# One written order per phase: a fused attention and mixture-of-experts block whose five engines get an order of their own for start, slot and end

### Which function is being tuned?

```
xn  = layernorm(x)
out = x + attention_block(xn) + ffn_block(xn)

attention_block(xn):
  q, k, v = split(xn @ w_qkv.T)
  att = softmax(q @ k.T * 128**-0.5)
  y = einsum('bqk,bvd->bqd', att, v)
  return layernorm(xn + y @ w_fc.T + b_fc) * gamma + beta

ffn_block(xn):
  h = rms(xn, n1_w);  q, k = rms(heads(h @ wq.T)), rms(heads(h @ wk.T));  v = heads(h @ wv.T)   # 16 heads of 8
  ao = causal_softmax(q k * 8**-0.5) @ v @ wo.T, its first 32 columns 0
  x1 = xn + ao;  xf = rms(x1, n2_w)
  wts = softmax(xf @ gate_w.T), the best 2 of 4, renormalised
  o0 = gelu(xf @ e0_up) @ e0_down;   o1 = silu(xf @ w1) * (xf @ w2) @ e1_down
  o2 = gelu(gelu(gelu(xf @ l1) @ l2) @ l3) @ l4;   o3 = gelu(gelu(xf @ down) @ up) @ out
  return x1 + sum(wts[e] * o[e]), the sum's first 32 columns 0
```

### What was edited?

It does five things.

1. `slot(t)` now runs only for t = 3 to 7. Ahead of it every engine has a list `ramp()` and behind it a list `drain()`, in which every step stands with its batch number. The slot's own order is new on every engine. The down layers of a batch now come one slot earlier (t-3), and L1, E1A and D3 two slots after the load (t-2).
2. `BANK_FILLS` becomes three tables, one for each phase, and most fills change bank: among others PV0 and PV1 go to `a`, PV3 to `odd`, XT and QKV0 to `even`, E0, E1B, S00 and Q0T to `pv`.
3. The root on VectorE has nine instructions instead of twelve: the halving goes into the guess, and one Newton step and one cubic step take the place of three Newton steps.
4. The gate on VectorE: the logits are read from PSUM directly (`logits_copy` goes), the not-a-number test needs no instruction of its own, the comparison of the four experts takes one instruction instead of four and the ties two small ones instead of two.
5. Waits are added for reuses that the old order made safe by itself (for example `pv_turn` waits for the `ao` of the batch before, `a0_softmax` for the other bank's read), GpSimd's constants are made in another order, and SyncE's loads and stores too: `load_acc(t-1)` now stands behind `store(t-3)`.

```diff
-BANK_FILLS = {
-    "a": (("QKV1", 1), ("Q0T", 1), ("S00", 2), ("S01", 2), ("FC", 2), ("QKT", 1), ("XT", 0), ("QKV0", 0)),
...
+SLOT_FILLS = {
+    "a": (("QKT", 1), ("U3", 3), ("PV0", 1), ("S01", 1), ("PV1", 1), ("E1A", 2),),
+    "pv": (("E0", 3), ("S00", 1), ("E1B", 3), ("Q0T", 0), ("GATE", 2), ("FC", 1), ("PV2", 1),),
+    "even": (("XT", 0), ("QKV0", 0), ("L2", 3), ("L3", 3), ("DN0", 3), ("L1", 2),),
+    "odd": (("QKV1", 0), ("PV3", 2), ("WO", 2), ("XFT", 2), ("DN1", 3), ("D3", 2),),
+}
...
+            def slot(t):                        # SyncE
+                load_x(t + 1)
                 store(t - 3)
+                load_acc(t - 1)
...
+            def slot(t):                        # TensorE, complete
+                x_turn(t)
+                up_layer(t - 3, "E0", e0uT)
+                qkv_project(t, 0)
+                qk_turn(t - 1)
+                qkv_project(t, 1)
+                square_layer(t - 3, "L2", l2T, l1_h, "L1")
+                a0_scores(t - 1, 0)
+                weigh_v(t - 2, 3)
+                find_maxima(t - 1)
+                scores(t - 1, 0)
+                square_layer(t - 3, "L3", l3T, l2_h, "L2")
+                up_layer(t - 3, "E1B", e1T[:, HID:])
+                e3_up_layer(t - 3)
+                wo_project(t - 2)
+                scores(t - 1, 1)
+                weigh_v(t - 1, 0)
+                down(t - 3, 0)
+                q0_project(t)
+                xf_turn(t - 2)
+                a0_scores(t - 1, 1)
+                scores(t - 1, 2)
+                gate(t - 2)
+                down(t - 3, 1)
+                weigh_v(t - 1, 1)
+                scores(t - 1, 3)
+                up_layer(t - 2, "L1", l1T)
+                fc_row(t - 1)
+                up_layer(t - 2, "E1A", e1T[:, 0:HID])
+                weigh_v(t - 1, 2)
+                up_layer(t - 2, "D3", e3dT)
...
+                a0_max(t - 1, 1)                # VectorE, the last part of its slot
+                ln_normalise(t + 1)
+                rsqrt_input(t)
+                gate_finite(t - 2)
...
+                down(t - 3, 0, 1)
+                newton_error(t)
+                down(t - 3, 1, 0)
...
+                h0_norm(t - 2)
+                down(t - 3, 1, 1)
+                down(t - 3, 1, 2)
+                down(t - 3, 1, 3)
                 pv_turn(t - 1, 1)
...
-                then(V.tensor_scalar(qk_t[:].bitcast(I32), qk_ms[:].bitcast(I32), 1, None, ALU.logical_shift_right),
...
+                then(V.tensor_scalar(qk_y[:].bitcast(I32), qk_ms[:].bitcast(I32), -0.5, float(RSQRT_SEED), ALU.mult,
+                                     ALU.add), "guess", n)
```

More of the change, by code:

```diff
@@ L17 @@
 MASK_OUT = -1e30
-RSQRT_SEED = 0x5F3759DF
-BANK_FILLS = {
[4 rows of a table removed]
-}
-HEAD_FILLS = ("XT", "QKV0", "QKV1", "Q0T")
-BANK_OF = {fill: bank for bank, fills in BANK_FILLS.items() for fill, _ in fills}
-def fill_ordinals(batches, slots):
-    table, count = {}, dict.fromkeys(BANK_FILLS, 0)
-    def filled(fill, batch):
-        if 0 <= batch < batches and (fill, batch) not in table:
-            table[fill, batch] = count[BANK_OF[fill]]
-            count[BANK_OF[fill]] += 1
-    for fill in HEAD_FILLS:
-        filled(fill, 0)
-    for t in range(slots):
-        for fills in BANK_FILLS.values():
-            for fill, lag in fills:
-                filled(fill, t - lag)
+RSQRT_SEED = 0x5F1FFFF9
@@ L49, in fill_ordinals @@
+BANK_OF = {fill: bank for bank, fills in SLOT_FILLS.items() for fill, _ in fills}
+def fill_ordinals(batches):
+    table = {}
+    for bank in BANKS:
+        order = list(RAMP_FILLS[bank])
+        for t in range(FIRST_SLOT, LAST_SLOT):
+            order += [(fill, t - lag) for fill, lag in SLOT_FILLS[bank] if 0 <= t - lag < batches]
+        order += DRAIN_FILLS[bank]
+        table.update({filled: k for k, filled in enumerate(order)})
     return table
@@ L251, in store, with ramp, drain @@
                 sp.dma_start(rows_of(out, n), acc[n % 2][:]).then_inc(out_done[n % 2], 16)
-            for t in range(BATCHES + 3):
-                load_x(t)
-                load_acc(t - 2)
-                store(t - 3)
+            def ramp():
+                load_x(2)
+                load_acc(0)
+                load_acc(1)
+                load_x(3)
+            def slot(t):
+                load_x(t + 1)
+                store(t - 3)
+                load_acc(t - 1)
+            def drain():
+                store(5)
+                store(6)
+                load_acc(7)
+                store(7)
+            ramp()
+            for t in range(FIRST_SLOT, LAST_SLOT):
+                slot(t)
+            drain()
             for p in range(2):
@@ L492, in _ @@
+            ramp()
+            for t in range(FIRST_SLOT, LAST_SLOT):
                 slot(t)
+            drain()
         @block.scalar
         def _(act):
-            ahead = 0
             act.dma_start(col_set[:], cols).then_inc(s["cols_in"], 16)
@@ L1173, in _ @@
                 searching = True
-                for t in range(SLOTS):
+                ramp()
+                for t in range(FIRST_SLOT, LAST_SLOT):
                     slot(t)
+                drain()
         @block.tensor
```

926 lines of the change are left out of this document (694 added, 232 removed), and 3 rows, old and new, of the table BANK_FILLS.

### Where does the old version spend its time?

How to read it: one execution, slowest core, us unless ns; L and a number is a source line. 1 busy time by engine, 2 the same in 40 slices (tenths; PEclk the granted TensorE clock), 3 DMA queues, 4 the chain that set the end, 5 groups by cost and what they waited for, 6 DMA issues and landing times.

```text
span 227.1 us, 6339 instructions
## 1 busy us (share of the span) xinstructions
PE 205.7 (91%) x2184; PEld 152.3 (67%) x2184; DVE 163.4 (72%) x608; ACT 160.2 (71%) x310; POOL 112.8 (50%) x227
## 2 busy tenths in 40 slices
PE   7666897689999999999999999999999999997882
PEld 7463454367768676767687777787677787765661
DVE  2491487968958995899489978889689667657604
ACT  2305577657898789878987989698987997642730
POOL 3836248842827464656545562729285337506000
PEclk9997699969999999999999999999999999999999
DMA  4901000000000100011000200020001000100001
GB/s 123 395 16 46 4 0 4 1 0 3 0 4 3 49 20 4 0 41 36 0 3 1 74 1 3 0 72 0 4 1 49 0 3 7 44 0 3 23 3 30
DMA packets 7569, 6.08 MB, mean 27 GB/s; under 512 B 624, under 2 KB 7024, under 8 KB 7536
## 3 DMA queue, kind: packets, MB, share of 16 engines
...
q10 hardware_dynamic: 288, 0.21, 0.3%
...
## 4 chain that ended last, share of the span: by engine, by line
PE 74%; DVE 12%; issue 6%; ACT 4%; POOL 3%; POOLq 0%; ACTq 0%; DVEq 0%
PE even_ps L1359 13%; PE scores_ps L1244 10%; PE odd_ps L1345 7%; PE pv_ps L1273 7%; PE a_ps L1214 6%; PE even_ps L1345 5%; PE even_ps L1389 5%; PE odd_ps L1389 3%; PE odd_ps L1371 3%; PE pv_ps L1277 3%; PE a_ps L1186 3%; PE a_ps L1288 2%; DVE acc L1056 2%; PE scores_ps L1461 2%; DVE qk_t L884 2%
## 5 line engine op out<-in xcount | busy, mean ns | idle before, releaser
L325 POOL TENSOR_SCALAR_AFFINE_SELECT probs<-probs 128x512 f32<-128x512 f32 x64 | 40.6, 640 | 45.0 <-ACT probs L507 44.3
L507 ACT ACTIVATE probs<-scores_ps 128x768 f32<-128x768 f32 x64 | 49.9, 809 | 4.7 <-PE scores_ps L1244 4.5
L1244 PE MATMUL scores_ps<-qT,kT 32*128 32x128 f32 (+1 forms) x512 | 31.6, 363 | 0.3 <-ACT probs L507 0.2
L1359 PE MATMUL even_ps<-l_h,mid 128*128 128x256 f32 x128 | 30.7, 383 | 1.0 <-ACT l_h L569 1.0
L1244 PEld LDWEIGHTS scores_ps<-qT,kT 32*128 32x128 f32 x512 | 24.3, 192 | 10.2 <-issue 9.2
L1359 PEld LDWEIGHTS even_ps<-l_h,mid 128*128 128x128 f32 x128 | 23.4, 190 | 6.2 <-ACT l_h L569 2.1
L1345 PE MATMUL odd_ps<-xfT,up 128*128 128x256 f32 x80 | 22.1, 391 | 0.4 <-DVE acc L1056 0.4
L1273 PE MATMUL pv_ps<-probs,v_aug 128*32 128x256 f32 x256 | 20.5, 391 | 1.0 <-DVE pv_rows L836 0.4
L569 ACT ACTIVATE l_h<-even_ps 128x512 f32<-128x512 f32 x24 | 14.6, 607 | 8.1 <-PE even_ps L1359 7.1
L1345 PE MATMUL even_ps<-xfT,up 128*128 128x256 f32 x64 | 19.0, 422 | 0.0
L569 ACT ACT_TABLE_LOAD x14 | 18.0, 1283 | 0.3
...
## 6 DMA issues: line engine op xcount, KB each, us to landing
x_sb<-in_x SPq DMA_DIRECT2D x8, 128.0 KB, 2.5
acc<-in_x SPq DMA_DIRECT2D x8, 128.0 KB, 2.2
out<-acc SPq DMA_DIRECT2D x8, 128.0 KB, 1.9
...
```

Source lines behind the costliest of these rows:

```text
L325: nc.gpsimd.affine_select(out=own, in_=own, compare_op=ALU.is_ge, fill=0.0, base=0, pattern=[[0, 2 * TILES], [1, P]], channel_multiplier=- ...
L507: nc.scalar.activation(probs[g % 2][:, 2 * half:2 * half + 2, 0:SEQ + P], scores_ps[:, 2 * half:2 * half + 2, 0:SEQ + P], ACT.Exp).then_in ...
L1244: ins = T.matmul(ps, kT[p][rows, g, kt * P:(kt + 1) * P], qT[p][rows, kt * P:SEQ], start=kt == 0, stop=kt == 1 and not searching, tile_pos ...
L1359: ins = T.matmul(ps_of(fill)[:, m * SEQ:(m + 1) * SEQ], wT[:, at_col:at_col + P], src[:, ci, :], start=(ci == 0), stop=(ci == HC - 1))
```

### How long did it take before?

| what | value |
|---|---|
| median of three runs | 229.57 us (227.87 to 229.62) |
| profiled execution, its own time | 228.94 us |
| its span from first to last instruction | 227.1 us |
| TensorE busy | 205.7 us, 91% |
| VectorE / ScalarE / GpSimd busy | 163.4 / 160.2 / 112.8 us |
| mean granted TensorE clock | 0.977 of full |
| DMA | 6.08 MB, 27 GB/s mean |

### What was predicted before the run?

TensorE was taken as full in the middle, so only start and end could gain: ramp 46.2, five slots 121.5, drain 45.3 and tail 4.3 gave a 217.3 us span, plus 1.84 for 219.1 us; range 213 to 227.

### Did it help?

The edit saved 6.5% of the run time.

The changed kernel takes **213.38 us** (median of four runs, 212.66 to 214.19), the kernel before 229.55 (four runs). The ratio is 0.9347, with a 95% interval of 0.930 to 0.9394. The forecast was 219.1 us, with a range of 213 to 227: the direction and the places were right, the gain was 16.2 us instead of 10.5, and the time lies on the value of the rival in which everything fits (213.4). The range held by only 0.4 us, and two of the four runs (212.97 and 212.66) lie under it. The profiled execution takes 212.97 us, its span 211.3.

What follows compares the result with a forecast made beforehand.

Steps and rivals of the forecast that it cites:

- everything fits: Rival for the whole kernel: slots at 23.85 us, ramp 44, drain 44, together 213.4 us; chance 0.18.
- What bounds the kernel: TensorE is full in the middle with holes at both ends; 9 us won at the start, 3 at the end, 2 lost in slots.
- Worth nothing of itself in a slot: Root and gate on VectorE: about 1.2 us less work per slot wins nothing there, as VectorE is not the bound.
- Slots 24.3: Middle: each of five slots takes 24.3 us, 121.5 in all; low end 23.85 a slot, high end 25.3.
- GpSimd meeting: In VectorE's stretch before the turn, one instruction slowed by a GpSimd tensor_tensor running beside it: +0.5 us a slot.
- Ramp 46.2: Start: ScalarE's list is longest and puts x_turn of batch 3 at 46.2 us; low end 41.3, high end 50.
- half clock: In the ramp, TensorE runs QKV, PV0 and scores at half clock up to some 26 us, as before.
- Drain 45.3: End: 43.7 us of matmuls plus holes, 45.3 us to the last down layer; low end 43.7, high end 49.
- my three holes: TensorE waits in the drain: WO(6) and its softmax bank 0.3, exps ahead of scores(7,2) 0.5, last U3 gelu 0.7 us.
- Slack of 2.1 us at the last adds: Drain: GpSimd's two adds end at 41.8 us, batch 7's first down layer is ready at 43.9; nothing on the path.
- Table loads: ScalarE: four a slot before and after, 26 in all, adding nothing to slots; the skill's 1.38 us drain got no chance.
- slower rival: VectorE's stretch ahead of E1A becomes a ring; decides from +2.6 us a slot over 24.3, giving 234 us; chance 0.05.

Runs made afterwards that it cites:

- old-root run: The changed kernel with the old twelve-step root alone, the gate kept short: 217.79 us, 5.1 more than the changed kernel beside it.
- late waits: Changed kernel with each expert's down layer waiting only for its own hidden layer, D3 ahead of E1A, and small matmuls 12 and 2 instead of 10: 213.27 us.

### Why the prediction came out as it did

- **What bounds the kernel:** right. The gain lies in start and end: up to WO(1) 9.9 us (I had 9), from WO(5) on 4.9 (3), and in the four slots between 1.0, where I had a loss of 2 over five.
- **"Worth nothing of itself in a slot" (root and gate): wrong**, and the most instructive miss. For the old order root and gate together were indeed worth nothing (1.0024), though there a wait for the gate's bank hid what the start won. In the new one their absence costs 10 us of the 16, about half of it by the root alone. I costed the edit in the frame of the old slot, where VectorE has slack as an engine. I had even counted the stretch that matters, 5.5 us with its turn due 0.1 us before E1A, but with the short arithmetic already in it, and never asked what the long one would do there.
- **Slots 24.3: too long by 0.66.** 0.5 of it is the GpSimd meeting that I put in. The stretch from `a0_max` to the end of the turn takes 5.58 us (107.16 to 112.74) against my 5.5 without a meeting. The old-root run shows that such a meeting was a few tenths away. The rest, and that the slots fell below my low end of 23.85, is the 0.43 by which TensorE's busy time fell, of which the wait ahead of E1A gives some back. Fewer changes of shape can explain it, but that is in part argued; I had taken TensorE's 23.7 as a floor for "the same matmuls", and it is one only for the same order.
- **Ramp 46.2: too late by 2.3.** The step that failed is the half clock carried over from the old start to 20 to 26 us; the granted clock was 1.00 there. ScalarE's list shows the place. Its exps for the scores (0,0) end at 20.82 (I had 21.1), those for (0,2) at 26.20 (28.8), and from there on the lead over my list stays between 2.4 and 3.1 us, up to the first gelu (43.74; I had 46.1). What half clock costs was 1.5 us in the kernel without the 16 small matmuls, at 14 to 18, and up to 2.6 in the old start. No run has the new ramp with half clock at 20 to 26.
- **Drain 45.3: 44.7.** (43.7 and my three holes add up to 45.2.) The last gelu's hole was 0.78 for 0.7; the others were smaller than I had (0.96 us of non-busy time in all against 1.5).
- **Slack of 2.1 us at the last adds: wrong.** It was 0.15, as GpSimd's chain hangs on `h0_norm` behind the gate on VectorE and not on the load. It cost nothing here, but it is what ate the late waits' gain.
- **Table loads:** 26, four a slot, as said. A drain of 1.38 us at each, by the Trainium skill (ScalarE: Activation LUTs, "What ACT_TABLE_LOAD costs"), is again not seen: ScalarE's work of 20.70 us a slot holds four loads of 1.28 us; with four drains it would be 26.2, an estimate from the page's figure, and a slot ends after 23.45.
- **Rivals.** "Everything fits" had the time to 0.1 us, in part by luck: its ramp and drain of 44 came out at 43.9 and 44.7, but its slots of 23.85 were 0.2 too long each, and the errors of slots and drain partly cancel. The slower rival's mechanism is real. It decides as soon as the long root is in, at 1.0 to 1.5 us a slot, not at 2.6; with that it would still have stayed well under the old time.
